# The layer stage of a graph transformer begun inside the last group of items, with GpSimd making two of the four scaled products of each chunk

## What was changed

Nothing of what is computed changes, only its order, its engines and its places.
A chunk of the layer stage is started as soon as the last item that can touch its blocks has been added (`final_items`), so chunks 0 to 4 stand among the maxima, the weights, the sums and the adding of the last group, in one written order for each engine; sums of the last group go between blocks in TensorE's order. The loops over chunks are written out on the four compute engines.
Of the four scaled products of a chunk VectorE makes 0 and 1, GpSimd 2 and 3. ScalarE normalises the rows of chunks 0 to 5 (before, VectorE did), from a shift that VectorE makes. The last group's weights are one exponential into SBUF, then a copy of each batch's weights by ScalarE; `weigh_last` multiplies four items at once where `weigh_item` did one. The products get two tiles in `q_all` and `onehot`, turns and outputs other PSUM banks, and the first two loads of x and of the base rows are issued while the last group still gathers, in the part of `kv` of the first four batches of the group before it.

```diff
...
-        h3 = Space(onehot, 2 * G * P)
-        anb = [h3.take(NB * CN).rearrange("p (b n) -> p b n", b=NB) for _ in range(2)]
+        assert s3.at <= G * 2 * D and NB * CN <= min(BLOCKS * D, G * P)
+        anb = [Space(t, NB * CN).take(NB * CN).rearrange("p (b n) -> p b n", b=NB) for t in (q_all, onehot)]
+        last_weights = fwd
...
-        LAST_SBANKS = [4, 5, 0, 2, 3]
-        FIRST_PART = 3
+        POOL_TERMS = (2, 3)
+        TURN_BANKS = (0, 2)
+        OUT_BANKS = ((3, 1), (6, 7))
+        def parts_of(ch):
+            return ((0, 3), (3, CB)) if ch < 3 else ((0, CB),)
+        def parts_before(ch):
+            return sum(len(parts_of(c)) for c in range(ch))
+        def final_items(ch):
+            return min(TILES + ch * CB + CB - 1, GROUPS * G)
+        assert TILES - 1 + BLOCKS <= GROUPS * G
...
-        def last_out(c, n):
-            if c == CB - 1:
-                return PB[6][:, 0:D]
-            return PB[4 + c // 4][:, c % 4 * D:(c % 4 + n) * D]
+        def out_of(ch, c, n):
+            if ch == CHUNKS - 1 and c == CB - 1:
+                return PB[4][:, 0:D]
+            return PB[OUT_BANKS[ch % 2][c // 4]][:, c % 4 * D:(c % 4 + n) * D]
...
-            def weigh_item(g, par, b, u):
...
+            def weigh_last(b):
+                g = GROUPS - 1
+                if b == 0:
+                    dve.wait_ge(s_last_weights, 1)
+                dve.wait_ge(s_item_sums, g * 2 * NBATCH + 2 * (b - WR) + 2)
+                rows = rows_of(1, b)[:, :, D:2 * D]
+                o, l0 = b // (IL // 4) * H * IL, b % (IL // 4) * 4
+                each = last_weights[:, o:o + H * IL].rearrange("p (h l) -> p l h", h=H)[:, l0:l0 + 4, :]
+                v.tensor_tensor(wv[:, b % WR, :, 0:D].rearrange("p u (h k) -> p u h k", h=H),
+                                rows.rearrange("p u (h k) -> p u h k", h=H),
+                                each.unsqueeze(3).broadcast_to([P, 4, H, DK]), ALU.mult).then_inc(s_weighted, 1)
...
-            g = GROUPS - 1
...
-            def products3(ch, par):
-                ag = agg[:, bass.ds(ch * (CB * W), CB * W)].rearrange("p (c w) -> p c w", c=CB)
+            def factors(ch):
+                dve.wait_ge(s_added, final_items(ch))
+                ag = agg[:, ch * CB * W:(ch + 1) * CB * W].rearrange("p (c w) -> p c w", c=CB)
                 chained(v.tensor_scalar(rden, ag[:, :, D:W], 1e-30, None, ALU.max), s_factors, ch * V3, 1)
                 chained(v.reciprocal(rden, rden), s_factors, ch * V3, 2)
-                cab = ca[:, bass.ds(ch * (CB * NB), CB * NB)].rearrange("p (c b) -> p b c", b=NB)
-                chained(v.tensor_tensor(factor[par], rden.unsqueeze(1).broadcast_to([P, NB, CB, H]),
+                if ch >= 2:
+                    dve.wait_ge(s_products_by_pool, parts_before(ch - 1))
+                cab = ca[:, ch * CB * NB:(ch + 1) * CB * NB].rearrange("p (c b) -> p b c", b=NB)
+                chained(v.tensor_tensor(factor[ch % 2], rden.unsqueeze(1).broadcast_to([P, NB, CB, H]),
                                         cab.unsqueeze(3).broadcast_to([P, NB, CB, H]), ALU.mult),
                         s_factors, ch * V3, V3)
-                after(dve, s_products_turned, ch - 1, CB, 0)
...
+            def part(ch, k):
+                ag = agg[:, ch * CB * W:(ch + 1) * CB * W].rearrange("p (c w) -> p c w", c=CB)
+                if k == 0 and ch == 0:
+                    dve.wait_ge(s_edge_queries, GROUPS * NBATCH)
+                if k == 0 and ch == 1:
+                    dve.wait_ge(s_item_sums, (GROUPS - 2) * 2 * NBATCH + -(-NB * CN // (2 * P)))
+                if k == 0 and ch >= 2:
+                    dve.wait_ge(s_products_turned, (ch - 1) * CB)
+                c0, c1 = parts_of(ch)[k]
+                for b in range(POOL_TERMS[0]):
+                    pr = v.tensor_tensor(anb[ch % 2][:, b, c0 * D:c1 * D].rearrange("p (c h k) -> p c h k", c=c1 - c0, h=H),
+                                         ag[:, c0:c1, 0:D].rearrange("p c (h k) -> p c h k", h=H),
+                                         factor[ch % 2][:, b, c0:c1].unsqueeze(3).broadcast_to([P, c1 - c0, H, DK]),
+                                         ALU.mult)
+                pr.then_inc(s_products_made, 1)
...
             def residual(ch, par):
...
-                    v.scalar_tensor_tensor(y[par][:, c0 * D:c1 * D], PB[4 + 2 * par + h][:, 0:(c1 - c0) * D],
+                    v.scalar_tensor_tensor(y[par][:, c0 * D:c1 * D], out_of(ch, c0, c1 - c0),
...
-            def normalise(ch, par):
+            def inverse(ch):
                 dve.wait_ge(s_deviation, ch + 1)
                 v.reciprocal(rstd, rstd).then_inc(s_inverse_deviation, 1)
                 dve.wait_ge(s_inverse_deviation, ch + 1)
-                after(dve, s_stored, ch, 16, 0)
-                for c in range(CB):
-                    v.tensor_scalar(yo[:, c * D:(c + 1) * D], y[par][:, c * D:(c + 1) * D],
-                                    mv[:, c, 0:1], rstd[:, c:c + 1], ALU.subtract, ALU.mult)\
-                        .then_inc(s_normalised, 1)
+                v.scalar_tensor_tensor(shift, mv[:, :, 0], -1.0, rstd, ALU.mult, ALU.mult).then_inc(s_shift, 1)
...
-            def stage3(ch, par, first=False):
...
+            g = GROUPS - 1
+            late = adding(g - 1, ADDS[0] + ADDS[1])
+            scans, carried, tops, differences = maxima(g, 1, GROUPS // 2 - 1)
+            batches = [adding(g, (2 * b, 2 * b + 1)) for b in range(NBATCH)]
+            def batch(b):
+                for add in batches[b]:
+                    add()
+            v.memset(eps, EPS)
+            late[0]()
+            late[1]()
+            factors(0)
+            part(0, 0)
+            scans()
+            late[2]()
+            late[3]()
+            part(0, 1)
+            carried()
+            late[4]()
+            late[5]()
+            tops()
+            late[6]()
+            late[7]()
+            differences()
+            factors(1)
+            part(1, 0)
+            part(1, 1)
+            late[8]()
+            late[9]()
+            residual(0, 0)
+            weigh_last(0)
+            rescale(g)
+            weigh_last(1)
+            batch(0)
+            factors(2)
+            part(2, 0)
+            inverse(0)
+            part(2, 1)
+            weigh_last(2)
+            batch(1)
+            weigh_last(3)
+            batch(2)
+            residual(1, 1)
+            factors(3)
+            inverse(1)
+            part(3, 0)
+            weigh_last(4)
+            batch(3)
+            weigh_last(5)
+            batch(4)
+            residual(2, 0)
+            factors(4)
+            inverse(2)
+            part(4, 0)
+            weigh_last(6)
+            batch(5)
+            weigh_last(7)
+            batch(6)
+            residual(3, 1)
+            factors(5)
+            inverse(3)
+            part(5, 0)
+            batch(7)
+            residual(4, 0)
+            factors(6)
+            inverse(4)
+            part(6, 0)
+            residual(5, 1)
+            inverse(5)
+            dve.wait_ge(s_shift, CHUNKS - 1)
+            dve.wait_ge(s_normalised, (CHUNKS - 2) * CB)
             finish(CHUNKS - 1, 0)
...
-            store_pair(PAIRS - 1)
-            sp.wait_ge(s_base_stored, 16 * PAIRS)
-            sp.wait_ge(s_weighted, (GROUPS - 1) * NBATCH)
             whole = BLOCKS - 1
             rest = N - whole * P
...
                 sp.dma_start(out[bass.ds(ch * CN, CN), :].rearrange("(c p) d -> p c d", p=P),
                              oc[:, :, :]).then_inc(s_stored, 16)
-            assert CHUNKS % 2 == 1
+            assert 4 * CN <= 4 * 4 * 2 * D and 2 * CB <= 2 * (GROUPS - 4)
+            sp.wait_ge(s_weighted, (GROUPS - 2) * NBATCH + 4)
+            sp.wait_ge(s_base_stored, 16 * (GROUPS - 4))
             load(0, 0)
             load(1, 1)
+            store_pair(PAIRS - 1)
+            sp.wait_ge(s_base_stored, 16 * PAIRS)
             with sp.Fori(0, CHUNKS // 2 - 1) as it:
...
+            for ch in range(CHUNKS):
+                pool.wait_ge(s_factors, ch * V3 + V3)
+                if ch == 0:
+                    pool.wait_ge(s_edge_queries, GROUPS * NBATCH)
+                if ch == 1:
+                    pool.wait_ge(s_item_sums, (GROUPS - 2) * 2 * NBATCH + -(-NB * CN // (2 * P)))
+                if ch >= 2:
+                    pool.wait_ge(s_products_turned, (ch - 1) * CB)
+                ag = agg[:, ch * CB * W:(ch + 1) * CB * W].rearrange("p (c w) -> p c w", c=CB)
+                for c0, c1 in parts_of(ch):
+                    for b in POOL_TERMS:
+                        pr = g_.tensor_tensor(
+                            anb[ch % 2][:, b, c0 * D:c1 * D].rearrange("p (c h k) -> p c h k", c=c1 - c0, h=H),
+                            ag[:, c0:c1, 0:D].rearrange("p c (h k) -> p c h k", h=H),
+                            factor[ch % 2][:, b, c0:c1].unsqueeze(3).broadcast_to([P, c1 - c0, H, DK]), ALU.mult)
```

(186 more changed lines are left out.)

41 lines of the change are left out of this document (6 added, 35 removed).

## The program it belongs to

```python
q, k, v = (decomp(x, node_type, w_comp, w_basis) for each of q, k, v)   # H = 8 heads of DK = 16
e = (q[dst] * kt[edge_type, src]).sum(-1) * relation_pri[edge_type] * scale
m = segment_max(e, dst); ex = exp(e - m[dst]); a = ex / segment_sum(ex, dst)[dst]
agg = segment_sum(a[..., None] * vt[edge_type, src], dst)               # 6250 x 128
out = decomp(agg, node_type, w_comp_a, w_basis_a) + x @ loop_weight + bias
return layernorm(x + relu(out))
```

## Baseline

| | |
|---|---|
| time, median of 3 runs | 1369.43 us (1369.21 to 1372.4) |
| the profiled execution's own time, and its span | 1369.01 us, 1367.3 us |
| busy over the span | PE 1067.7 us (78%), VectorE 1003.8 (73%), ScalarE 785.9 (57%), GpSimd 891.4 (65%) |
| granted TensorE clock over the span | 0.859 |
| last scores of the last group made | 1247.2 us |
| last item added; first product of the layer stage begun | 1280.1 us; 1281.29 us |
| TensorE, 1300 to 1350 us, for each 10 us | 10.00 us busy, clock 1.00 |
| VectorE in the same five stretches | 9.37, 9.30, 9.26, 8.87, 9.22 us busy |
| loads of a chunk of the layer stage | 448 KB of base_rows and 384 to 448 KB of x |

### One profiled run, no edit

How to read it: one execution, slowest core, us unless ns; L and a number is a source line. 1 busy time by engine, 2 the same in 40 slices (tenths; PEclk the granted TensorE clock), 3 DMA queues, 4 the chain that set the end, 5 groups by cost and what they waited for, 6 DMA issues and landing times.

```text
span 1367.3 us, 30242 instructions
## 1 busy us (share of the span) xinstructions
PE 1067.7 (78%) x6847; PEld 876.6 (64%) x6848; DVE 1003.8 (73%) x2909; ACT 785.9 (57%) x2221; POOL 891.4 (65%) x930
## 2 busy tenths in 40 slices
PE   6999999677777776777876787777777687676798
PEld 3545544567667665666766676766666676665798
DVE  6797748687777676767767676777767677676797
ACT  3767767666666565666555555655555665451244
POOL 3566717777777777777777777777777777772000
PEclk9999999988888788888788777888778878886899
DMA  6989785334443444344434444433444443433043
GB/s 194 371 323 363 294 325 149 105 113 119 120 115 113 116 117 117 116 115 119 116 109 117 120 114 117 117 116 112 116 117 114 120 116 111 116 112 95 2 124 104
DMA packets 109637, 194.50 MB, mean 142 GB/s; under 512 B 23354, under 2 KB 75413, under 8 KB 103197
## 3 DMA queue, kind: packets, MB, share of 16 engines
q0 software_dynamic: 41680, 113.71, 29.1%
q1 hardware_dynamic: 65868, 78.84, 16.5%
q10 hardware_dynamic: 1920, 0.36, 0.2%
HBM read 134.15 MB, written 59.48 MB: 142 GB/s over the span
## 4 chain that ended last, share of the span: by engine, by line
POOL 32%; PE 27%; issue 20%; DVE 12%; DVEq 4%; ACT 2%; DMA 2%; POOLq 1%; ACTq 0%; SPq 0%
POOL kv L1292 32%; PE pb L1622 6%; DVE agg L766 3%; PE pb L1693 3%; PE pb L1787 3%; PE pb L1900 3%; PE pb L1643 3%; DVEq L737 3%; PE pb L1735 2%; PE pb L1878 2%; DMA kv<-table,idx_now 1%; PE pb L1724 1%; DVE work L721 1%; DVE kv L471 1%; ACT work L1421 1%
## 5 line engine op out<-in xcount | busy, mean ns | idle before, releaser
L1292 POOL DMA_INDIRECT kv<-table,idx_now x832 | 790.4, 950 | 289.1 <-issue 247.1
L766 DVE TENSOR_TENSOR agg<-agg,pb 128x136 f32 x832 | 241.3, 290 | 204.4 <-issue 75.3
L1787 PE MATMUL pb<-work,onehot 128*128 128x136 f32 x1664 | 327.1, 329 | 72.2 <-DVE agg L766 38.9
L1787 PEld LDWEIGHTS pb<-work,onehot 128*128 128x128 f32 x1664 | 272.4, 229 | 93.2 <-issue 71.2
L1735 PE MATMUL pb<-q_all,work 128*128 x1664 | 263.6, 310 | 0.5 <-ACT work L1434 0.2
L1434 ACT ACTIVATE work<-pb 128x512 f32<-128x512 f32 x208 | 123.5, 594 | 239.5 <-PE pb L1724 236.8
L1421 ACT ACTIVATE work<-lane,neg_lane 128x128 f32<-128x128 f32 x800 | 252.9, 389 | 0.0
L1735 PEld LDWEIGHTS pb<-q_all,work 128*128 128x128 f32 x1664 | 240.4, 222 | 6.9 <-issue 5.9
L1724 PE MATMUL pb<-ident,onehot 128*128 128x128 f32 x832 | 157.0, 320 | 58.3 <-ACT onehot L1428 53.0
L613 DVE TENSOR_TENSOR work<-kv,pb 128x512 f32<-128x512 f32 x208 | 142.2, 684 | 66.7 <-DMA kv<-table,idx_now 44.5
L1724 PEld LDWEIGHTS pb<-ident,onehot 128*128 128x128 f32 x832 | 110.1, 162 | 82.7 <-ACT onehot L1428 74.7
(11 more groups left out here) (214 smaller groups left out, 1283.6 us busy)
## 6 DMA issues: line engine op xcount, KB each, us to landing
table<-kv SPq DMA_DIRECT2D x49, 1024.0 KB, 5.6
kv<-table,idx_now POOLq DMA_INDIRECT x832
seg<-item_bias SPq DMA_DIRECT2D x52, 64.0 KB
kv<-base_rows SPq DMA_DIRECT2D x7, 448.0 KB, 5.1
kv<-in_x_dram SPq DMA_DIRECT2D x8, 384.0 KB, 5.6
pair<-in_x_dram SPq DMA_DIRECT2D x24, 128.0 KB
base_rows<-pair SPq DMA_DIRECT2D x24, 128.0 KB
onehot<-in_x_dram SPq DMA_DIRECT2D x7, 384.0 KB
```

The lines of the kernel that those rows point to most:

```text
L766: v.tensor_tensor(a, a, PB[banks[i // 2 % len(banks)]][:, (i % 2) * 256:(i % 2) * 256 + W], ALU.add).then_inc(s_added, 1)
L1292: pool.indirect_dma_start(out=kv[:, o:o + 2 * D], out_offset=None, in_=table, in_offset=bass.IndirectOffsetOnAxis(ap=idx_now[par][:, i:i + ...
L1787: mm = t_.matmul(PB[banks[k % len(banks)]][:, u * 256:u * 256 + W], onehot[:, o:o + P], wv[:, b % WR, h * 2 + u, :], start=True, stop=True)
```

## Measured

Change in run time: +0.68%.

| | before | changed |
|---|---|---|
| time, median | 1369.55 us (10 runs) | 1379.04 us (9 runs) |
| ratio to before, 95% interval | | 1.0068, 1.0058 to 1.0078 |
| span of the profiled execution | 1367.3 us | 1377.2 us |
| last add of the main loop begins | 1247.15 us | 1248.26 us |
| from there to the end | 120.1 us | 128.9 us |

A forecast was written before the change was run, and what follows sets the result against it. TensorE alone was taken to bound the layer stage, 1.55 us a block. Removing the 36 us head and putting back 27 us wins 9 us: 1360 us from 1369.4, 8 times in 10 between 1352 and 1367.

The forecast's parts named there:

- the head of 36 us: Between the last group's last scores (1247.2 us) and the layer stage's first turn (1283.31 us), TensorE not full; 36 us removed.
- The work put back: Beside the layer stage's blocks: sum matmuls 14 us, small matmuls of the maximum 4 us, plus waits and late copies; together 27 us.
- the first products: In the layer stage, a wait of about 4 us for the first scaled products, put back against the gain.
- chunks 1 and 2: At their start VectorE makes maxima, products and residual in one order; about 2 us put back.
- late copies: In the layer stage, ScalarE puts three or four normalised blocks between two copies; about 3 us put back.
- the way to 1374 us: Early loads beside gathers and VectorE's one order stall each of 7 chunks by 2 us, adding 14 us; slower: 0.08.
- Fast enough: GpSimd's products in the layer stage: near 2.09 us each, two 4.2 us in a chunk of 11 us; chunk 1 may wait.
- The loads beside the last gathers: The layer stage's two first loads, 1.8 MB, run beside the last gathers; named within the strongest way to a slower result.
- The finish: The end of the kernel, claimed to be unchanged.

## Looking back

### Why the prediction was wrong

It forecast 1360 us, 9 us faster; measured were 1379 us against 1369.6, a ratio of 1.0068 (1.0058 to 1.0078). Below, the tail is the time from the last add of the main loop to the end of the profiled execution: 120.1 us before, 128.9 us in the changed kernel.

**The main cause.** In the last group of items VectorE and TensorE wait for each other in a loop once for each chunk, 18.6 us long where TensorE has 13 us of work and VectorE 12.9 us. VectorE's part is 11.5 us in one written order: it adds a batch of four item sums (1.7 us), then makes residual and statistics of a finished chunk (3.5 us), the factors, and the products of the next chunk. TensorE's part is 7.1 us: four blocks and the sums that the next adds wait for. Neither engine was short of time by its total; each stood while the other did its part. It was shown by moving the sums alone in TensorE's order, with no work added or taken: with four blocks ahead of them (the change) the chunks stood 18.6 us apart and the ratio was 1.0068, with two blocks 16.9 us and 1.0032, with one 14.8 us and 0.9993. The last is 9.7 us of tail out of 128.9, as much as the kernel had lost.

**The overlap.** That TensorE alone bounds the layer stage before, 1.55 us a block, and that the head of 36 us held idle time, was right. The first turn (transpose of a block's products on TensorE) did come at 1258.0 us in place of 1283.3. The work put back was sized rightly too: 12.2 us of sums in the stage against 14 forecast, and 3.3 us of small matmuls for the maximum against 4.

**The waits, the step that failed.** The prediction added 4 us for the first products, 2 us for chunks 1 and 2 and 3 us for late copies, 9 us in all. TensorE stood 25.4 us: 8.0, 2.3 and 10.6 us at these three, and 4.5 us at the heads of chunks 3 to 6, for which nothing had been set. These 16.4 us, 1.1 us of a later start of the tail and 1.8 us at the end are about the 19 us between 1360 and 1379. The waits were put down one by one as costs of an engine's order; that products, adds, sums and residual close into a loop was not looked for. The nearest to it was named as the way to 1374 us: one order of work on VectorE that stalls each chunk by 2 us. Any slower outcome was given 8 chances in 100. A turn of the loop took 5.5 us more than TensorE's work in it.

**The late copies.** The reason given was that ScalarE puts three or four normalised blocks between two copies. The 10.6 us were something else: ScalarE stood for the variance ahead of its square root, and the copies stood behind it.

```profile
1320.90 0.30 ACT L1623 ACTIVATE kv<-kv 128x7 f32<-128x7 f32 x1 [6.24 <-DVE kv L903]
```

L903 is the end of VectorE's statistics. Yet this wait was not the cause either. With the root put two copies later it vanished from the list and the kernel took more time (ratio 1.0096): waits of 5.7 to 5.9 us appeared ahead of three chunks, and behind them TensorE's granted clock was 0.50 for the blocks that the loop waits for. When the residual was put behind the products as well, the ratio was 1.0084: the products came early, and the root then stood 6.9 us for the statistics. How much of the loop each of the two paths would hold alone stays open; both start from the same stretch of VectorE.

**GpSimd.** "Fast enough" was right by its own time, 2.18 us a product against 2.09 forecast, and wrong for VectorE: one pair of GpSimd's products takes 4.31 us,

```profile
1322.01 4.31 POOL L1380 TENSOR_TENSOR q_all<-agg,kv 128x896 f32<-128x896 f32 x2 [14.30 <-DVE kv L865]
```

and VectorE's two products and a small operation beside it took 5.1 us, where two products alone took 2.09 us and four with the small operation 4.3 us. The help cost VectorE 0.8 us a chunk. The page SBUF — State Buffer of the Trainium skill, section "SBUF: two separate sides", says that GpSimd and VectorE operations with two inputs in SBUF share a pair of ports under an exclusive lock, so that one blocks for the whole of the other's instruction. The trace agrees as far as it goes: VectorE's product that took 1.03 us alone took up to 2.6 us there, and the small operation 1.54 us in place of 0.17, longer by 1.4 to 1.6 us, which is most of one GpSimd product of 2.18 us. With all products on VectorE the tail was 2.0 us shorter and the ratio 1.0040.

**The first products.** The change reads the 32 block numbers of the last group into registers ahead of the stage, and the prediction gave that no price. VectorE stood 4.92 us there, 1.95 before. With the numbers read batch by batch it was 1.90 us, the tail 3.8 us shorter and the ratio 1.0034.

**The loads beside the last gathers** were named as a danger and did not show: VectorE waited 4.1 us for the gathered rows of the last two batches, before and after. The main loop's last add began 1.1 us later, and between the profiled executions of the kernels with small edits it moved from 1247.5 to 1251.4 us. **The finish** was called unchanged and was 1.8 us longer: ScalarE waited 2.2 us for the store of chunk 5 to leave the one output tile, which it now fills itself later than VectorE did.

```profile
1370.65 1.65 ACT L1636 ACTIVATE kv<-kv 128x128 f32<-128x128 f32 x4 [2.18 <-DMA out_dram<-kv]
```

**What the change was worth.** With the sums behind two blocks instead of four, all products on VectorE and the numbers batch by batch, the same early start took a ratio of 0.9953 (0.9939 to 0.9966), a gain of 6.4 us. So the overlap holds about two thirds of the 9 us that were forecast; as it was written, its orders lost more than that.

### What to carry to other kernels

When two stages are laid over each other, don't add up the busy times of each engine alone: follow one turn of the written orders from engine to engine (what must A have done before B goes on, and how much unrelated work stands in A's order ahead of it), and compare the length of that loop with the busiest engine's work. Shorten the loop by moving the item that the other engine waits for ahead of unrelated work, and not by removing the largest wait of the list: that one can be a parallel path, and taking it away can make things worse. A helper engine is worth its time only after what it costs the engine that it helps.

### What was not expected of the hardware

- VectorE's product of 896 elements with both inputs in SBUF: 1.03 us alone, 1.84 us on average beside GpSimd's (one of two 2.6 us); an operation on 7 columns rose from 0.17 to 1.54 us.
- TensorE's granted clock behind a wait. Behind each of three waits of 5.7 to 5.9 us four turns took 1.11 us in place of 0.66, and behind the second of them the clock was 0.50 for at least 4 us of full work (1332 to 1336 us). Behind waits of 3.5 to 3.7 us eight matmuls took 1.16 us twice and 2.08 us once in the changed kernel, and 1.97 to 2.08 us all three times in the kernel that reads its block numbers batch by batch. Behind a wait of 2.5 us four turns took 1.12 us in one kernel; in another they took 0.66 us, and the clock fell to 0.50 within the next two us. Behind waits of 1.7 us they took 0.66 us. So a wait of the same length did not always cost the same here.
- Block numbers read into registers by VectorE's sequencer cost 0.09 us each (3.0 us for 32) when nothing else runs under them.
